# Weighing one half item in eight by C between two turns on TensorE in a selective-scan kernel

**Profile.** How to read it: one execution, slowest core, us unless ns; L and a number is a source line. 1 busy time by engine, 2 the same in 40 slices (tenths; PEclk the granted TensorE clock), 3 DMA queues, 4 the chain that set the end, 5 groups by cost and what they waited for, 6 DMA issues and landing times. The chain is left out here.

```text
span 27746.9 us, 602100 instructions
## 1 busy us (share of the span) xinstructions
PE 26560.8 (96%) x242880; PEld 20104.5 (72%) x242880; DVE 25760.8 (93%) x24446; ACT 19518.7 (70%) x38384; POOL 23393.8 (84%) x10688
## 2 busy tenths in 40 slices
PE   9999999998999999999899999999989999999998
PEld 6776775775777677577577767767857776775785
DVE  8998998998899899899889989989978998998997
ACT  6776775775677677577567767757756776775775
POOL 7996995995799699599579969959948996995994
PEclk9999999999999999999999999999999999999999
DMA  3332333331333233233233323323313332332331
GB/s 109 105 102 83 107 106 87 109 108 56 100 105 104 84 107 106 85 109 108 56 100 106 104 85 105 107 84 109 111 53 103 106 102 84 105 108 86 107 109 56
DMA packets 3556222, 2683.36 MB, mean 97 GB/s; under 512 B 3255588, under 2 KB 3258876, under 8 KB 3294920
## 3 DMA queue, kind: packets, MB, share of 16 engines
q1 hardware_dynamic: 481544, 2622.33, 26.4%
q10 hardware_dynamic: 3071872, 22.20, 6.3%
HBM read 2545.73 MB, written 111.15 MB: 96 GB/s over the span
## 5 line engine op out<-in xcount | busy, mean ns | idle before, releaser
L1071 POOL TENSOR_TENSOR regB<-regB,regA 128x1024 f32<-128x1024 f32 x9216 | 21492.0, 2374 | 523.4 <-ACT carry L931 495.2
L1034 DVE TENSOR_TENSOR_SCAN regB<-regB,carry,ps 128x512 f32<-128x512 f32 x16128 | 19032.8, 1256 | 72.2 <-PE ps L819 63.6
L942 ACT ACTIVATE regB<-regB,a_neg 128x512 f32<-128x512 f32 x18432 | 12176.7, 709 | 1.2 <-issue 0.3
L819 PE MATMUL ps<-regA,regB 64*128 64x128 f32 x147456 | 10749.6, 285 | 100.9 <-DVE regB L1034 57.2
L819 PEld LDWEIGHTS ps<-regA,regB 64*128 64x128 f32 x147456 | 9012.8, 188 | 2395.0 <-issue 2134.0
L833 PE MATMUL ps<-ident,regB 128*128 128x128 f32 x73728 | 10070.5, 280 | 353.7 <-POOL regB L1071 216.4
L833 PEld LDWEIGHTS ps<-ident,regB 128*128 128x128 f32 x73728 | 7940.1, 141 | 2218.6 <-issue 775.9
L931 ACT ACTIVATE carry<-regB 128x2 f32<-128x2 f32 x9216 | 1886.0, 205 | 5516.4 <-DVE regB L1034 4936.1
L1034 DVE TENSOR_TENSOR_SCAN regB<-regB,ps 128x512 f32<-128x512 f32 x2304 | 2602.9, 1198 | 385.1 <-PE ps L819 319.4
L1061 POOL TENSOR_TENSOR regB<-regB,u 128x512 f32<-128x512 f32 x1140 | 1613.8, 1416 | 0.0
L403 POOL TENSOR_TENSOR regB<-regB,u 128x512 f32<-128x512 f32 x12 | 15.2, 1264 | 1598.5 <-DVE regB L451 1598.5
(11 more groups left out here) (117 smaller groups left out, 14520.2 us busy)
## 6 DMA issues: line engine op xcount, KB each, us to landing
regA<-c SPq DMA_DIRECT2D x1536, 1024.0 KB, 4.7
regA<-eye SPq DMA_DIRECT2D x384, 2048.0 KB, 7.6
x_keep<-regA SPq DMA_DIRECT2D x16, 1536.0 KB, 12.4
regA<-x_keep SPq DMA_DIRECT2D x16, 1536.0 KB, 11.1
regB<-xd SPq DMA_DIRECT2D x128, 192.0 KB
pad<-x_in SPq DMA_DIRECT2D x10, 1536.0 KB, 16.1
regA<-x_in SPq DMA_DIRECT2D x8, 1536.0 KB, 11.2
xd<-regB SPq DMA_DIRECT2D x64, 192.0 KB
```

The lines of the kernel that those rows point to most:

```text
L819: mm = nc.tensor.matmul(b.rearrange("p (t s) -> p s t", s=2), dtuT[at, up, q, :], diag[at, cp, q, g], start=True, stop=True)
L942: nc.scalar.activation(decays[:, g % 2, s], dt[:, up, :], ACT.Exp, scale=a_neg[:, c[0], d, 2 * g + s:2 * g + s + 1]).then_inc(a_made, 1)
L1034: nc.vector.tensor_tensor_scan(ring[:, g % RING, s, way], decays[:, g % 2, s, way], b[:, s, way], 0.0 if begun else carry[:, d, at:at + 1] ...
L1071: nc.gpsimd.tensor_tensor(ring[:, g % RING], ring[:, g % RING], c_all[:, g], ALU.mult).then_inc(g_made, 1)
```

**Timings so far.**

| what | value |
|---|---|
| time, median of 3 runs | 27725.67 us (27721.11 to 27731.52) |
| profiled execution: its own time, its span | 27748.65 us, 27746.9 us |
| PE (TensorE matmul) busy | 26560.8 us (96%) |
| DVE (VectorE) busy | 25760.8 us (93%) |
| POOL (GpSimd) busy | 23393.8 us (84%) |
| ACT (ScalarE) busy | 19518.7 us (70%) |
| mean granted TensorE clock | 0.982 of full speed |
| ScalarE copy of 128 x 512 from PSUM (L914) | 575 ns |
| ScalarE copy of 128 x 2 (L931) | 205 ns |
| GpSimd dt times u, 128 x 512 (L1061) | 1416 ns |

**Computes.**

```python
def step(h, inp):
    ut, dtt, bt, ct = inp
    dA = jnp.exp(dtt[..., None] * A)
    h = dA * h + (dtt * ut)[..., None] * bt[:, :, None, :]
    y = jnp.einsum('bkdn,bkn->bkd', h, ct)
    return (h, y)
...
dt = jax.nn.softplus(dts + dt_bias[None, :, :, None])
...
ys = ys + Ds.reshape(1, K, D_INNER, 1) * xs
```

**Change tried.** Half item 3 of each unit (`TURNED`) is not weighed by GpSimd. TensorE turns each of its two scanned states into bank T_BANK (four 128 x 128 turns each, `turn_h`), ScalarE copies each out in four 128 x 128 copies whose scale per partition is C (`weigh_turned`), and in the next unit TensorE turns both back into the bank of y (eight turns, `turn_weighed`). The eight turns of `sums` for that half item go. The last addition of softplus moves from VectorE to GpSimd, in front of dt times u. The places in the unit are set anew. SyncE loads C for these copies, 128 x 2 x 4 per chunk. The third tile of `sp_t` is given up, and `z_w` holds half of w_in.

```diff
 EYE = QS * NS * RT
-PE_LAG, PE_Z, PE_SKIP, PE_Y, PE_TR = 3, 1, 4, 5, 6
-ACT_B, ACT_COL, ACT_IN, ACT_LOG, ACT_YT, ACT_Y, ACT_TR = 4, 1, 2, 3, 3, 6, 7
-DVE_DT = 3
-POOL_DTU = 3
+PE_LAG, PE_Z, PE_SKIP, PE_HT, PE_H, PE_Y, PE_TR = 3, 0, 3, 4, 5, 6, 7
+ACT_B, ACT_COL, ACT_IN, ACT_LOG, ACT_YT, ACT_H0, ACT_H1, ACT_TR, ACT_Y = 4, 0, 1, 2, 3, 5, 6, 7, 7
+DVE_DT = 2
+TURNED = POOL_DT = 3
 PW = W + 2
...
         dts = regB[:, o:o + T]; o += T
-        sp_t = regB[:, o:o + 3 * T].rearrange("p (s t) -> p s t", s=3); o += 3 * T
+        sp_t = regB[:, o:o + 2 * T].rearrange("p (s t) -> p s t", s=2); o += 2 * T
         yT = regB[:, o:o + T]; o += T
+        hT = (regB[:, o:o + T], xd_odd[:, T:2 * T]); o += T
         decays = regB[:, o:o + 4 * T].rearrange("p (q s t) -> p q s t", q=2, s=2); o += 4 * T
...
         carry = sb("carry", [P, NDB, NS])
-        z_w = xd_odd[0:CB, T:4 * T].rearrange("p (c e) -> p c e", c=NCB)
+        cT = sb("cT", [P, 2, 2, QS])
+        z_w = xd_odd[0:CB, 2 * T:2 * T + NCB * DI].rearrange("p (c e) -> p c e", c=NCB)
...
+            def weighed(c, d, g):
+                return unit(c, d) * (PAIRS - 1) + g + (g < TURNED)
             def par_of(c, par, this, d):
...
-                                sp.wait_ge(g_made, half(this, NDB - 1, 2 * h + 1) + 1)
+                                sp.wait_ge(g_made, weighed(this, NDB - 1, 2 * h + (2 * h + 1 != TURNED)))
                                 load_c(after, h)
+                            wait(sp, h_kept, 2 * NDB * S)
+                            load_cT(after, 1 - par)
                         else:
...
                             sp.dma_start(xT[:, 0], x_half_of(l, b, 0)).then_inc(x_half0, 16)
-                            sp.dma_start(z_w, w_in[l]).then_inc(zw_loaded, 16)
+                            sp.dma_start(z_w, w_in[l][:, :, DI:]).then_inc(zw_loaded, 16)
                     chunks(sp, step)
...
-                        wait(pe, dt_made, unit(c, d))
+                        wait(pe, sp_half, unit(c, d))
                         if d == 0:
...
                         pe.wait_ge(dtu_made, unit(c, d) + 1)
+                        wait(pe, h_kept, 2 * unit(c, d))
                         for q in range(QS):
...
                             wait(pe, y_kept, U - 1)
-                        pe.wait_ge(g_made, J + 1)
+                        if g == TURNED:
+                            turn_h(c, d, 1, yT_mm)
+                            return
+                        pe.wait_ge(g_made, weighed(c, d, g))
                         for s in range(2):
...
                         mm.then_inc(yT_mm, 1)
+                    def turn_h(c, d, s, turned):
+                        pe.wait_ge(scanned, 2 * half(c, d, TURNED) + 2)
+                        pe.wait_ge(dtT_made, unit(c, d) + 1)
+                        wait(pe, h_kept, 2 * unit(c, d) + s)
+                        for q in range(QS):
+                            at = slice(q * P, (q + 1) * P)
+                            mm = nc.tensor.matmul(ps[:, T_BANK, at], ring[:, TURNED % RING, s, at], ident[:],
+                                                  start=q == 0, stop=q == QS - 1, is_transpose=True)
+                        mm.then_inc(turned, 1)
...
+                    def turn_weighed(c, d, up):
+                        pe.wait_ge(h_kept, 2 * unit(c, d) + 2)
+                        for s in range(2):
+                            for q in range(QS):
+                                at = slice(q * P, (q + 1) * P)
+                                mm = nc.tensor.matmul(ps[:, Y_BANK + up, at], hT[s][:, at], ident[:],
+                                                      start=False, stop=False, is_transpose=True)
+                        mm.then_inc(h_turned, 1)
...
                                     project_dt(*nxt)
+                                if nxt and g == PE_TR:
+                                    pe.wait_ge(dtT_made, unit(this, d) + 1)
+                                    turn_dtu(*nxt)
+                                if g == PE_H:
+                                    turn_h(this, d, 0, h_mm)
                                 if (old := behind(this, before, d, g, PE_LAG)):
...
                                     start_y(old[0], old[1], par_of(old[0], par, this, old[1]))
+                                if g == PE_HT and (old := behind(this, before, d, 0, PAIRS)):
+                                    turn_weighed(old[0], old[1], par_of(old[0], par, this, old[1]))
                                 if g == PE_Y and (old := behind(this, before, d, 0, PAIRS)):
                                     turn_y(old[0], old[1], par_of(old[0], par, this, old[1]))
-                                if nxt and g == PE_TR:
-                                    pe.wait_ge(dtT_made, unit(this, d) + 1)
-                                    turn_dtu(*nxt)
                     chunks(pe, step)
...
                     start_y(LAST, NDB - 1, (1 + NDB - 1) % 2)
+                    turn_weighed(LAST, NDB - 1, (1 + NDB - 1) % 2)
                     turn_y(LAST, NDB - 1, (1 + NDB - 1) % 2)
...
                         nc.scalar.activation(yT, ps[:, Y_BANK + up, :], ACT.Copy).then_inc(yT_kept, 1)
+                    def weigh_turned(c, d, s, cp):
+                        U = unit(c, d)
+                        if s == 0:
+                            act.wait_ge(h_mm, U + 1)
+                        else:
+                            act.wait_ge(yT_mm, half(c, d, TURNED) + 1)
+                        if d == 0:
+                            act.wait_ge(cT_loaded, (c[3] + 1) * 16)
+                        if U == 0:
+                            act.wait_ge(odd_stored, odd_all(l))
+                        wait(act, h_turned, U)
+                        for q in range(QS):
+                            at = slice(q * P, (q + 1) * P)
+                            kept = nc.scalar.activation(hT[s][:, at], ps[:, T_BANK, at], ACT.Copy,
+                                                        scale=cT[:, cp, s, q:q + 1])
+                        kept.then_inc(h_kept, 1)
...
                                                          scale=dsum[:, g:g + 1])
-                                if g == ACT_COL and (old := behind(this, before, d, 0, PAIRS)):
-                                    gather_y(old[0], old[1])
                                 if nxt and g == ACT_IN:
...
                                     spread(after, 1 - par)
+                                if g == ACT_COL and (old := behind(this, before, d, 0, PAIRS)):
+                                    gather_y(old[0], old[1])
                                 if g == ACT_YT and (old := behind(this, before, d, 0, PAIRS)):
                                     keep_yT(old[0], old[1], par_of(old[0], par, this, old[1]))
+                                if nxt and g == ACT_TR:
+                                    keep_turned(*nxt, np_)
                                 if g == ACT_Y and (old := behind(this, before, d, 0, PAIRS)):
                                     keep_y(old[0], old[1], par_of(old[0], par, this, old[1]))
-                                if nxt and g == ACT_TR:
-                                    keep_turned(*nxt, np_)
+                                if g == ACT_H0:
+                                    weigh_turned(this, d, 0, par)
+                                if g == ACT_H1:
+                                    weigh_turned(this, d, 1, par)
                     chunks(act, step)
...
                 def _(dve):
-                    def make_dt(c, d, up):
+                    def bound_log(c, d):
                         U = unit(c, d)
                         dve.wait_ge(sp_ln, U + 1)
-                        nc.vector.scalar_tensor_tensor(ps[:, Z_BANK, :], sp_t[:, 2], LN_SLACK, ps[:, Z_BANK, :],
+                        nc.vector.scalar_tensor_tensor(sp_t[:, 1], sp_t[:, 1], LN_SLACK, ps[:, Z_BANK, :],
                                                        ALU.add, ALU.min).then_inc(sp_half, 1)
-                        dve.wait_ge(sp_half, U + 1)
-                        wait(dve, a_made, 2 * PAIRS * (U - 1))
-                        nc.vector.tensor_tensor(dt[:, up, :], ps[:, Z_BANK, :], sp_t[:, 0],
-                                                ALU.add).then_inc(dt_made, 1)
...
                         wait(dve, yT_mm, J - RING + 1)
+                        if g == (TURNED + RING) % PAIRS:
+                            wait(dve, carried, J - RING + 1)
                         if J == 1:
...
                                 if nxt and g == DVE_DT:
-                                    make_dt(*nxt, par_of(nxt[0], par, this, nxt[1]))
+                                    bound_log(*nxt)
                     chunks(dve, step)
...
                 def _(pool):
+                    def make_dt(c, d, up):
+                        U = unit(c, d)
+                        pool.wait_ge(sp_half, U + 1)
+                        wait(pool, a_made, 2 * PAIRS * (U - 1))
```

(23 more changed lines are left out.)

**Outcome.** The edit cost 3.0% of the run time.

The changed kernel takes 28,555.25 us, the median of 4 runs (28,535.12 to 28,578.49), against 27,728.6 us for the kernel before (4 runs): ratio 1.0298, 95% interval 1.0285 to 1.0311, 827 us or 3.0% slower. The profiled execution has a span of 28,533.3 us, 786 us more than before, and the mean granted TensorE clock is 0.983 of full speed, against 0.982 before.

A forecast was written before the change was run, and what follows sets the result against it. TensorE was to bound the kernel: its floor of 19.5 to 19.7 us, 0.86 us of turns and 0.2 to 0.4 us of waiting give 20.8 us a unit, plus 840 us, so 28,550 us (range 28,050 to 29,150).

The forecast's parts named there:

- The bound: In the scan VectorE, GpSimd and TensorE are full at once; with VectorE and GpSimd relieved, the time rests on TensorE.
- The small terms: VectorE loses an addition, about 0.7 us; GpSimd loses a 2.33 us weighing, gains an addition of at most 1.42 us.
- TensorE's floor: TensorE's own pace, 2.12 us between groups of inputs, with few waits for GpSimd: 19.5 to 19.7 us a unit.
- The size of the turns: On TensorE eight turns go out and 4 + 4 + 8 come in: net plus 0.86 us a unit.
- The friction: Bank T_BANK, emptied by ScalarE between three turns, makes TensorE wait 0.2 to 0.4 us before the next unit's first inputs.
- The sum: Unit of 20.8 us, plus 0.73 us on 1152 units, or plus 840 us: 28,550 us.
- The other side: TensorE's 2.12 us pace hides waits that fit the turns; VectorE sets 19.8 us units, about 27,400 us; faster: chance 0.12.

**Why the prediction was right, and which term stood in the wrong place.**

The main cause of the 3.0% is TensorE. It was already nearly full, and the change gives it 16 turns per unit where 8 went, which costs 0.87 to 0.88 us a unit. Runs with parts of the change split the whole as follows. Unit lengths are those of a layer with 13 rows in the projection of dt, first in the first and third, then in the second and fourth of a scan's directions; before the change a unit took about 20.1 us:

| step | ratio to before | difference | unit, us |
|---|---|---|---|
| GpSimd and VectorE relieved, TensorE's turns as before | 0.9836 | -0.0164, about -455 us | 19.70, 19.93 |
| turns out and back added, with plain copies | 1.0198 | +0.0362, about +1,005 us | 20.58, 20.81 |
| copies scaled by C, four for one: the change | 1.0298 | +0.0100, about +280 us | 20.69, 21.05 |

The differences give the whole because each row starts from the one above it; that is no proof. The first two rows ran on a chip on which the kernel before took 27,809 us, the change on one where it took 27,729 us. Without that scaling the three steps are -369, +996 and +200 us, and the unit lengths bear out the last two. So the relief is known only as 370 to 455 us and the scaled copies as 200 to 280 us.

**The bound.** The prediction said that three engines are full at once and that, with two of them relieved, TensorE sets the unit. Right: in 200 us VectorE fell from 199.55 to 189.14 us busy and GpSimd from 199.83 to 183.21, while TensorE stayed at 198.60. With eight turns left out of the changed kernel the ratio to the kernel before fell from 1.0298 to 0.9928, with eight more it rose to 1.0630, and the unit moved by 0.87 us each time. The small terms held too: the addition that VectorE lost had taken 0.69 us, the one that GpSimd got takes 1.28 us. One figure was misread without effect: 2.33 us per half item is GpSimd's, VectorE's two scans took 18.84 / 8 = 2.36 us.

**TensorE's floor.** It was read as 19.5 to 19.7 us a unit, from the step of 2.12 us that TensorE makes where it catches up and from its 0.59 us of waits for GpSimd. With the two other engines relieved and the number of turns kept, units took 19.70 us, and 19.93 us in the second and fourth of a scan's four directions, where ScalarE also gathers y in column order; 0.2 us of the latter is a wait for ScalarE (2.0 us in ten units). So the relief was worth only 0.3 to 0.4 us a unit by itself, because this floor came next.

**The size of the turns.** Net eight turns were put at 0.86 us from the weight loads of eight turns. With the turns out and back added to the relief alone, their copies on ScalarE made plain, the unit grew by 0.88 us, which is about 1,000 us on 1152 units. This term carries the result.

**The friction.** The prediction added 0.2 to 0.4 us for the bank that now serves three turns, waiting before the first inputs of the next unit. The amount was right on the mean and the place mostly wrong. At the forecast place units lose only 0.11 us: with ScalarE's eight scaled copies replaced by two plain ones the unit in the first and third direction fell from 20.69 to 20.58 us, and the idle time before the first inputs from 0.28 to 0.17 us, which groups of inputs that wait for nothing have too. The larger part, 0.36 us in every unit of the second and fourth direction, stood before the skip matmul. The new places let TensorE reach it at half item 3, while ScalarE, which does its column gather first there, was still to copy the turned sum. With the skip matmul moved back to half item 4, its place before the change, and nothing else changed the kernel took 28,355 us, ratio 1.0222, and the unit in those directions fell from 21.05 to 20.69 us. Only a part of this wait comes from ScalarE's scaled copies: with plain ones, and also without any turns out and back, 0.2 us of it remained. In those directions the part of a unit before the skip matmul follows ScalarE and not TensorE: in the third layer, where TensorE has about 0.14 us less to do in that part, the units of the first and third direction took 20.55 us, but those of the second and fourth still 21.05 to 21.07 us. So 0.0076 of the 0.0298 is a cost of the new places together with ScalarE's load, which the prediction did not look at; 0.11 us in all units and 0.36 us in half of them make a mean of 0.29 us, which happens to lie inside the forecast.

**The sum.** 20.8 us a unit was forecast and 20.69 and 21.05 us were measured, 20.87 us on the mean of the two; 28,550 us was forecast and 28,555 us measured. That the two times agree to 5 us is luck: the wait that was forecast came to 0.11 us instead of 0.2 to 0.4, and one that was not forecast, 0.36 us in half the units, made up for it. Without that one the kernel would have taken about 28,350 us, as the run with the skip matmul moved back did.

**The other side.** It was that the 2.12 us step hides waits into which the turns fit. It does not: eight more turns cost 0.87 us a unit, their full time, and with relief alone the unit stayed at 19.70 us or more although VectorE was idle for over 4 of 200 us.

**What to carry to other kernels.**

Where several engines are full at once, relieving some of them is worth only the distance to the next one's floor, here 0.3 to 0.4 us of a 20.1 us unit, and whatever pays for the relief must not be work of that next engine. The floor of an engine that looks full is read where it catches up after a delay: the shortest step between equal groups there, times the groups, plus the odd jobs. That floor can be another engine's in a part of the unit: in one layer 0.14 us less work on TensorE ahead of a place where it waits for ScalarE gave nothing back. When the places of work in a pipelined unit are moved, check for each consumer when its producer's engine gets to it in every variant of the unit: one place cost 0.36 us in half the units and was mended by one number.

**What the hardware showed beside that.**

Four scaled copies of 128 x 128 from PSUM on ScalarE took 1.14 us where one 128 x 512 copy without a scale takes about 0.6 us: about twice the time for the same data. Each small copy is recorded with 368 ns, and they follow each other every 0.26 us. No run separates the size of the copies from their scale. From the changed kernel's timeline:

```profile
3070.30 0.59 ACT L1000 ACTIVATE regB<-ps 128x512 f32<-128x512 f32 x1
...
3076.77 1.14 ACT L1017 ACTIVATE regB<-ps,cT 128x128 f32<-128x128 f32 x4 [1.93 <-PE ps L869]
```

The changed kernel's timeline, a layer whose projection of dt has 97 rows (the others have 13), against the 13-row layer:

```profile
2707.60 1.16 PE L837 MATMUL ps<-regA,regB 64*128 64x128 f32 x16
2708.69 1.12 PE L810 MATMUL ps<-regB,dt_w 13*128 13x512 f32 x2
...
2710.76 1.16 PE L837 MATMUL ps<-regA,regB 64*128 64x128 f32 x16
...
5254.36 1.16 PE L837 MATMUL ps<-regA,regB 64*128 64x128 f32 x16
...
5255.45 1.12 PE L810 MATMUL ps<-regB,dt_w 97*128 97x512 f32 x2
...
5257.39 1.16 PE L837 MATMUL ps<-regA,regB 64*128 64x128 f32 x16
```

The step with the larger matmul is the shorter one, 3.03 us against 3.16 us. Also, where 64-row weights follow 128-row ones, 0.17 us of idle weight-load time stand before the group in the timelines of the kernel before and of the changed one. The Trainium skill, page "TensorEngine Tiling (Array Packing)", section "Key Properties", says that changing the tiling mode drains TensorE. The shorter step with 97 rows and the idle 0.17 us agree with that, but no run here changed the row count alone, so the cause is not shown.
